# Context turns moved behind the first projections, second-batch context loads moved up, last sums signalled bank by bank

### What is the reference?

```python
x = x + cross_attention(layernorm(x), ctx, mask, Wq, Wk, Wv, Wo)   # 16 heads, 8 KV heads of 128; ctx 2 x 2048 x 512
x = x + state_space_mixer(layernorm(x), in_proj, conv, ..., out_proj)
x = x + moe_ffn(layernorm(x), gate_w, w1, w2, shared_w1, shared_w2)   # 16 experts, 6 per token, and a shared one
# layernorm has no scale: (x - mean) / sqrt(var + 1e-5)
# cross_attention: q = xn @ Wq; k, v = ctx @ Wk, ctx @ Wv; softmax(q k / sqrt(128)) v @ Wo
```

### What was edited?

Six pieces. The context turns of batch 0 no longer stand ahead of the normalised rows: two blocks stand in each of the units 0 to 7, on TensorE, ScalarE and VectorE alike. The query weights of each early unit are loaded ahead of the context load that used to precede them. The two batches of x have a semaphore each, and VectorE finishes the normalisation of the first before it takes up the second. For batch 1, four blocks instead of three are turned inside the first head's value stage, and the third and fourth context loads are issued ahead of the key, value and output weights; ScalarE does one softmax later and one output-weight split later there, with context splits between. The first key projection of batch 0 waits for all 16 blocks. The last step of the FFN signals after each of its four banks, VectorE adds each bank as it comes, and four half-row stores replace two.

```diff
-    EARLY_TURNS = 5
+    EARLY_TURNS = 6
...
             for b in range(BATCH):
-                sp.dma_start(t.x_res[:, b, :], x[b]).then_inc(x_in, 16)
+                sp.dma_start(t.x_res[:, b, :], x[b]).then_inc(x_in[b], 16)
+            load_wq(0)
             load_ctx(0, 0)
+            load_wq(1)
             load_ctx(0, 1)
-            load_wq(0)
+            load_wq(2)
             load_ctx(0, 2)
-            load_wq(1)
+            load_wq(3)
             load_ctx(0, 3)
-            load_wq(2)
-            load_wq(3)
...
                 if turning:
-                    load_ctx(1, 0)
-                    load_ctx(1, 1)
+                    for i in range(4):
+                        load_ctx(1, i)
                 load_wk(after + 1)
                 load_wv(after + 1)
+                if turning:
+                    load_ctx(1, 4)
+                    load_ctx(1, 5)
                 load_wo(2 * second)
                 if turning:
-                    for i in range(2, 2 * CH):
-                        load_ctx(1, i)
+                    load_ctx(1, 6)
+                    load_ctx(1, 7)
...
ScalarE
-            for i in range(4):
-                hi_ctx(0, i)
             hi_wq(0)
...
             for u in range(UNITS):
+                if u < 8:
+                    hi_ctx(0, 2 * u)
+                    hi_ctx(0, 2 * u + 1)
                 if u + 2 < UNITS:
                     hi_wq(u + 2)
-                if u < 6:
-                    hi_ctx(0, 4 + 2 * u)
-                    hi_ctx(0, 5 + 2 * u)
                 copy_q(u)
...
                 softmax(second, 0)
-                hi_wo(2 * first + 1 if after < HEADS else LAST - 1)
-                softmax(second, 1)
-                if after == KVH:
-                    for i in range(EARLY_TURNS - 2, SB - 2):
+                if after != KVH:
+                    hi_wo(2 * first + 1 if after < HEADS else LAST - 1)
+                    softmax(second, 1)
+                else:
+                    for i in range(EARLY_TURNS - 2, 7):
+                        hi_ctx(1, i)
+                    softmax(second, 1)
+                    hi_wo(2 * first + 1)
+                    for i in range(7, SB - 2):
                         hi_ctx(1, i)
...
VectorE: for each batch now moments, then rows; lo_ctx(0, i) as hi_ctx(0, i) above
...
TensorE: project_k
-                        pe.wait_ge(ctx_lo, SB * (h // KVH) + 4 * c + 4)
+                        pe.wait_ge(ctx_lo, SB * (h // KVH) + (4 * c + 4 if h else SB))
...
-            for i in range(4):
-                turn_ctx(0, i)
...
             for u in range(UNITS):
-                if u < 6:
-                    turn_ctx(0, 4 + 2 * u)
-                    turn_ctx(0, 5 + 2 * u)
+                if u < 8:
+                    turn_ctx(0, 2 * u)
+                    turn_ctx(0, 2 * u + 1)
                 project_q(u)
...
                     for i in range(EARLY_TURNS - 2, SB - 2):
                         turn_ctx(1, i)
-                        if i == 8:
+                        if i == 10:
                             project_out(first, 1)
...
FFN, end
             for b in range(BATCH):
-                sp.wait_ge(y_ready, 2 * b + 2)
-                sp.dma_start(out[b], t.x_res[:, b, :]).then_inc(stored, 16)
+                for h in range(2):
+                    at = slice(h * HALF, (h + 1) * HALF)
+                    sp.wait_ge(y_ready, 2 * b + h + 1)
+                    sp.dma_start(out[b][:, at], t.x_res[:, b, at]).then_inc(stored, 16)
...
-            dve.wait_ge(summed, STEPS)
             for b in range(BATCH):
                 for h in range(2):
+                    dve.wait_ge(summed, STEPS + 2 * b + h)
...
+                if at.r is None and at.phase == STEPS - 1:
+                    for n in range(2 * BATCH):
+                        accumulate_bank(pe, t, f, f.a_hi[:, at.par, :], f.a_lo[:, at.par, :], at.par, n, False,
+                                        True).then_inc(summed, 1)
```

More of the change, by code:

```diff
@@ L95, in attention_block @@
     UNITS = 2 * KVH
-    EARLY_TURNS = 5
+    EARLY_TURNS = 6
     LAST = 2 * HEADS - 1
-    x_in = sem("x_in")
+    x_in = [sem(f"x_in{b}") for b in range(BATCH)]
     ln_chain, ln_var, ln_std, ln_xn, ln_turned, ln_hi, ln_lo = (
@@ L470, in _ @@
                         hi_ctx(1, i)
-                elif after < HEADS:
+                if after != KVH and after < HEADS:
                     hi_k(after, range(3))
@@ L604, in add_out, with ln_rows @@
                     dve.tensor_tensor(t.x_res[:, b, at], OUT[n][:, :], t.x_res[:, b, at], ALU.add).then_inc(out_read, 1)
-            def ln_moments():
-                dve.wait_ge(x_in, 16 * BATCH)
+            def ln_rows():
                 for b in range(BATCH):
+                    dve.wait_ge(x_in[b], 16)
                     for n in range(2):
@@ L612, in ln_moments @@
                     dve.bn_aggr(t.meanvar[:, b, :], t.stats[:, b, :, :]).then_inc(ln_var, 1)
-            def ln_rows():
-                for b in range(BATCH):
                     dve.wait_ge(ln_std, b + 1)
@@ L629, in _ @@
             c_ln.link(dve.memset(t.eps[:, :], EPS))
-            ln_moments()
             ln_rows()
-            for i in range(4):
-                lo_ctx(0, i)
             lo_wq(0)
@@ L637, in _ @@
             for u in range(UNITS):
-                if u < 6:
-                    lo_ctx(0, 4 + 2 * u)
-                    lo_ctx(0, 5 + 2 * u)
+                if u < 8:
+                    lo_ctx(0, 2 * u)
+                    lo_ctx(0, 2 * u + 1)
                 if u + 2 < UNITS:
@@ L945, in project, with accumulate_bank @@
                              (t.xn_hi[:, k, :], t.xn_lo[:, k, :])) for k in range(KD)], True, True)
+def accumulate_bank(pe, t, f, hi, lo, s, n, first, last):
+    rows, at = slice(n // 2 * SEQ, (n // 2 + 1) * SEQ), slice(n % 2 * HALF, (n % 2 + 1) * HALF)
+    return split3(pe, t.bank[n][:, :], [((hi[:, rows], lo[:, rows]), (f.w_hi[:, s, 2, at], f.w_lo[:, s, 2, at]))], first, last)
 def accumulate(pe, t, f, hi, lo, s, first, last):
[L950 to L955, removed]
+    for n in range(2 * BATCH):
+        mm = accumulate_bank(pe, t, f, hi, lo, s, n, first, last)
     return mm
@@ L1663, in _ @@
             for b in range(BATCH):
-                sp.wait_ge(y_ready, 2 * b + 2)
-                sp.dma_start(out[b], t.x_res[:, b, :]).then_inc(stored, 16)
-            sp.wait_ge(stored, 16 * BATCH)
+                for h in range(2):
+                    at = slice(h * HALF, (h + 1) * HALF)
+                    sp.wait_ge(y_ready, 2 * b + h + 1)
+                    sp.dma_start(out[b][:, at], t.x_res[:, b, at]).then_inc(stored, 16)
+            sp.wait_ge(stored, 16 * 2 * BATCH)
         @block.gpsimd
@@ L1931, in add_up @@
                 pe.wait_ge(act_lo, at.times(1, 1))
-                accumulate(pe, t, f, f.a_hi[:, at.par, :], f.a_lo[:, at.par, :], at.par,
-                           at.r is None and at.phase == 0, at.phase == STEPS - 1).then_inc(summed, 1)
+                if at.r is None and at.phase == STEPS - 1:
+                    for n in range(2 * BATCH):
+                        accumulate_bank(pe, t, f, f.a_hi[:, at.par, :], f.a_lo[:, at.par, :], at.par, n, False,
+                                        True).then_inc(summed, 1)
+                else:
+                    accumulate(pe, t, f, f.a_hi[:, at.par, :], f.a_lo[:, at.par, :], at.par,
+                               at.r is None and at.phase == 0, False).then_inc(summed, 1)
             def body(at):
```

### Where does the old version spend its time?

One profiled execution on the slowest core, in us unless ns is written; L12 is line 12 of the kernel. 1 busy time (PEld: TensorE's weight loads), 2 busy tenths in 40 slices (PEclk: granted clock), 3 DMA queues, 4 the chain that ended last, 5 costly groups with the idle time before them and its releaser, 6 DMA issues. The chain is left out here.

```text
span 2017.7 us, 35207 instructions
## 1 busy us (share of the span) xinstructions
PE 1945.5 (96%) x13398; PEld 1793.0 (89%) x13398; DVE 1248.9 (62%) x2224; ACT 899.1 (45%) x1364; POOL 878.7 (44%) x448
## 2 busy tenths in 40 slices
PE   7999999789999997999999989999999999999998
PEld 6989889678989987899999889999999999999998
DVE  5353443435353456778787777666666666666664
ACT  4343443334343444555555544444444444444442
POOL 0111112001211212655556545666666666666664
PEclk9999999889999998999999989999999999999999
DMA  7311111121111123545488289999999999999990
GB/s 224 100 32 43 38 37 44 45 85 35 45 32 43 34 81 90 145 141 148 137 187 206 69 167 179 184 188 193 185 191 191 186 191 190 188 187 196 186 183 21
DMA packets 336308, 254.55 MB, mean 126 GB/s; under 512 B 52388, under 2 KB 327142, under 8 KB 336136
## 3 DMA queue, kind: packets, MB, share of 16 engines
q1 hardware_dynamic: 336136, 252.25, 59.8%
HBM read 251.14 MB, written 1.05 MB: 125 GB/s over the span
## 5 line engine op out<-in xcount | busy, mean ns | idle before, releaser
L1611 POOL TENSOR_TENSOR f_w_lo<-f_wt,f_w_hi 128x1024 fp32r<-128x1024 f32 x198 | 537.2, 2713 | 312.4 <-ACT f_w_hi L1607 308.3
L70 PE MATMUL bank<-t_xn_hi,f_w_hi 128*128 128x256 f32 (+1 forms) x2120 | 597.4, 282 | 5.3 <-issue 2.3
L71 PE MATMUL bank<-t_xn_lo,f_w_hi 128*128 128x256 f32 (+1 forms) x2120 | 594.0, 280 | 0.0
L72 PE MATMUL bank<-t_xn_hi,f_w_lo 128*128 128x256 f32 (+1 forms) x2120 | 593.6, 280 | 0.0
L70 PEld LDWEIGHTS bank<-t_xn_hi,f_w_hi 128*128 128x128 f32 (+1 forms) x2120 | 400.5, 189 | 12.0 <-issue 3.1
L71 PEld LDWEIGHTS bank<-t_xn_lo,f_w_hi 128*128 128x128 f32 (+1 forms) x2120 | 400.7, 189 | 5.0
L72 PEld LDWEIGHTS bank<-t_xn_hi,f_w_lo 128*128 128x128 f32 (+1 forms) x2120 | 400.3, 189 | 0.0
L1607 ACT ACTIVATE f_w_hi<-f_wt 128x1024 fp32r<-128x1024 f32 x297 | 314.0, 1057 | 81.2 <-DVE f_wt L1597 81.0
L1597 DVE STREAM_TRANSPOSE f_wt<-f_nat 128x512 f32<-128x512 f32 x396 | 245.7, 677 | 0.0
L1796 DVE TENSOR_TENSOR f_sgc<-bank,r_comb 128x256 f32<-128x256 f32 x99 | 42.0, 424 | 258.0 <-ACT bank L1712 253.5
L1712 ACT ACTIVATE bank<-bank 128x256 f32<-128x256 f32 x99 | 36.4, 368 | 337.0 <-PE bank L72 336.9
(11 more groups left out here) (304 smaller groups left out, 4180.3 us busy)
## 6 DMA issues: line engine op xcount, KB each, us to landing
f_nat<-in_L_ffn_w SPq DMA_DIRECT2D x352, 256.0 KB, 6.7
f_rows<-in_L_attn_in_proj_w SPq DMA_DIRECT2D x264, 128.0 KB, 2.9
m_nat_c<-in_L_attn_out_proj_w SPq DMA_DIRECT2D x32, 512.0 KB, 4.1
f_cols<-in_L_ffn_w SPq DMA_DIRECT2D x32, 512.0 KB, 11.2
f_rows<-in_L_ffn_w SPq DMA_DIRECT2D x32, 512.0 KB, 11.4
a_w_nat<-in_L_xattn_Wo SPq DMA_DIRECT2D x31, 512.0 KB, 3.7
f_cols<-in_L_ffn_w SPq DMA_DIRECT2D x32, 384.0 KB, 8.5
f_nat<-in_L_ffn_shared_w SPq DMA_DIRECT2D x44, 256.0 KB, 6.5
```

The costliest lines, as they stand in the source:

```text
L70: pe.matmul(out, sh, mh, start=first and i == 0, stop=False)
L71: pe.matmul(out, sh, ml, start=False, stop=False)
L72: mm = pe.matmul(out, sl, mh, start=False, stop=last and i == n - 1)
L1611: return eng.tensor_tensor(f.w_lo[:, at.par, w, :], f.wt[:, at.par, w, :], f.w_hi[:, at.par, w, :].bitcast(F32), ALU.subtract)
```

### How long did it take before?

| what | before |
| --- | --- |
| median of 3 runs | 2017.38 us |
| the profiled execution's own time | 2019.76 us |
| its span | 2017.7 us |
| granted TensorE clock, mean | 0.981 |
| TensorE busy | 1945.5 us (96%) |
| VectorE busy | 1248.9 us (62%) |
| ScalarE busy | 899.1 us (45%) |
| GpSimd busy | 878.7 us (44%) |

### Did it help?

New time over old: 1.0020, so close to no change.

The changed kernel took 2021.46 us (median of 14 runs) against 2017.26 us for the kernel before (14 runs): ratio 1.0020, 95% interval 1.0012 to 1.0028, so it is 4 us slower. The profiled execution took 2022.61 us, its span is 2020.5 us against 2017.7, TensorE's mean granted clock is 0.981 in both, and TensorE is busy 1949.2 us.

A forecast was written before the change was run, and what follows sets the result against it. The prediction took TensorE to bound the kernel, busy 96% of the span. Start 2, middle 6 and end 1.9 us summed to about 10 us gained: 2007.5 us, range 2003 to 2013.5.

The forecast's parts named there:

- TensorE bounds the kernel, so only its idle time counts: Whole kernel: TensorE is busy 96% of the span, so a change pays by the TensorE idle time it removes.
- The first projection starts 4.4 us sooner, of which 3.5 stay: Start: without four context splits ahead, the first projection starts 4.4 us sooner; 3.5 us kept, as eight turns come later.
- 1.5 us off, because the last block is turned two units later and the key projection may wait: Start: last context block turned in unit 7, first key weights loaded later, key projection behind unit 8 may wait; 1.5 us lost.
- Query weights holding ScalarE: Start: query weights behind turns might hold ScalarE and TensorE 1.5 us in each of eight units; 12 us lost, near 2021.
- Middle: 6 us gained: Second batch's context turns: earlier loads remove a 6.98 us TensorE wait, a held split costs 3 us; net 6 us gained.
- End: 1.9 us gained: End of the FFN: three of four adds, 2.48 us after the last matmul before, run under the matmuls; 1.9 us saved.

### Why was the prediction wrong?

The forecast was 2007.5 us, a gain of 10; measured were 2021.46 us, 4 us slower than before. The main cause is the order of loads at the start. One queue issues all loads in order. The change turned the context blocks two units later (a unit is one of the 16 query projections) and left the loads from unit 4 on in their old order. Query weights stand there behind context and key loads that wait for turned blocks, so they now came late, held ScalarE, and through it TensorE. The same order had done no such harm before: the tenth query weights were issued at 42.64 us and ScalarE waited 0.28 us for them; in the changed kernel they were issued at 49.92, and it waited 5.64 us.

That start costs 8.9 us: with it put back alone, the kernel took 2013.43 us (ratio to the kernel before 0.9976, against 1.0020 with it). With five query loads moved up in the queue and the rest of the change kept, the kernel took 2008.66 us, against 2018.01 for the kernel before in the same set of runs.

- *TensorE bounds the kernel, so only its idle time counts.* Right, if the half clock behind an idle stretch is counted with it: the loss at the start is nearly all waits of TensorE and half clock behind them.
- *The first projection starts 4.4 us sooner, of which 3.5 stay.* Right. It started 4.9 us sooner. After unit 1 the lead was 5.5 us, but four blocks fewer had been turned; at 0.4 us a block (eight transposes, two blocks, took 0.8) 3.9 us of it were real.
- *1.5 us off, because the last block is turned two units later and the key projection may wait.* This step failed; it was the only charge against the start in the sum. The wait was 4.08 us, and the 12 matmuls behind it then ran at half clock and took 5.3 us instead of 2.7, which makes 6.7 us in place of 1.5. Nor was the lateness of the key weights' own load the reason: the tenth query weights stood behind them in the queue, and ScalarE splits those first. With that one load moved ahead, the wait and the slow clock went and the kernel gained 6.5 us.
- *Query weights holding ScalarE* is the other step that failed: the sum put this hold at nothing. It stood in the forecast only as the way to the other side, at 12 us and 2021 us. That way came about: units 2 to 6 lost 5.7 us (the lead of 5.5 us became a lag of 1.0; 0.8 of that are two more blocks turned), 3.7 of it idle TensorE and the rest mostly half clock. With the query weights ahead of the context rows the kernel gained 5.9 us. The price of 12 us was about the sum of both holds, 5.7 here and about 7 at the key weights, but it was not eight equal holds. That the 2021 us were met so closely is partly luck: the measured time also holds the 3.9 us won ahead of the loss and, in the profile, 1.5 us lost further on, which that sum did not have. The chance of 3% given to a slower kernel was far too small for a queue order that could be read in the diff.
- *Middle: 6 us gained.* Right in mechanism; the size is less sure. In the two profiles the second batch's context turns take 5.2 us less (88.4 us instead of 93.6), half of it idle time and half a higher granted clock. The profiles of the four kernels that differ at the start alone have 86.1 to 86.9 us. By the medians, though, the middle and the end together bring only 4.6 us with the start put back, where 7.9 were forecast; what a usual run gains in the middle stays open. The wait of 6.98 us for a context load went; the new one, for a split held behind a softmax and an output-weight split, was 2.02 us where 3 were charged. But loads still came 1.4 us late twice, and from 400 to 420 us the granted clock averaged 0.76 (0.66 before).
- *End: 1.9 us gained.* Right: 1.8 us from the adds under the matmuls, and 0.7 more behind them, where the last store is half as large. From the FFN's last product to the end of the span it is 8.7 us in all five profiles with the new end, and 11.2 before.
- The 1.5 us lost between the middle and the end stood in no part of the forecast. The mixer alone took 2 us more: from its first transpose to its last 378.5 us; the trace of the kernel before and the four of the experiments have 376.5 to 376.8, also those with the whole start or the middle and end of the change in them. The granted clock goes with it: over the first 50 us of this stretch it averages 0.80 in the changed kernel's trace, 0.86 in that of the kernel before and 0.83 to 0.86 in the four others. So the loss is not shown to come with the change, and what made the clock lower in that one trace stays open.

### What carries over to other kernels?

When work is moved later, look at every load that waits for that work, and at every load behind it in the same issuing queue: those move later too, though nothing in their own conditions changed. Then follow the engine that consumes them in order, because a late operand there also holds what stands behind it, here a context split and the key weights' split. Issue first what has its condition already met, and put the load that must wait last.

The Trainium skill, page "DMA: Bandwidth & Descriptors", section "Anatomy of one DMA — SWDGE (gpsimd) path", says that a wait on a semaphore happens at the issuing sequencer before dispatch, and that the DMA engines never wait themselves. That section describes GpSimd's path, and the loads here are SyncE's. The traces agree on the first point for SyncE's queue: in the changed kernel the tenth query weights were issued at 49.92 us, behind the key weights' wait, and their split began at 55.20; issued ahead of that wait, their split began at 50.28. What the DMA engines themselves wait for, no run here shows.

### What did the runs show of the hardware?

Even a short gap was followed by the lower clock: TensorE was idle for 2.05 us up to 32.65, the granted clock in the next 4.4 us averaged 0.61, and in most of them the matmuls of 256 columns came every 0.21 us instead of 0.12. Not every gap of that length did it: behind TensorE's 1.89 us of waiting up to 21.01 in the kernel before, the clock of the next 6 us was 1.00. A late operand can thus cost more than its wait.

GpSimd and VectorE slowed each other. In the changed kernel GpSimd's split of the value weights ran beside VectorE's cast of the mask:

```profile
57.44 2.29 DVE L524 CAST a_mask_bias<-a_mask_raw 128x2048 bf16<-128x2048 uint8 x1
...
58.60 2.26 POOL L282 TENSOR_TENSOR a_wv_lo<-a_kv_nat,a_wv_hi 128x512 fp32r<-128x512 f32 x1
```

and with the tenth query weights loaded ahead they did not meet:

```profile
52.50 1.22 DVE L524 CAST a_mask_bias<-a_mask_raw 128x2048 bf16<-128x2048 uint8 x1
...
54.88 1.30 POOL L282 TENSOR_TENSOR a_wv_lo<-a_kv_nat,a_wv_hi 128x512 fp32r<-128x512 f32 x1
```

Each lost about 1 us. With the query weights put ahead of the context rows instead, the two met again and took 2.29 and 2.26 us. The Trainium skill, page "SBUF — State Buffer", section "Who interferes with whom", says that a cast on VectorE can take the port pair that it shares with GpSimd, and that whichever is issued first holds the pair for its whole instruction while the other waits. The times nearly fit: GpSimd's split of the key weights ran from 57.14 to 58.64, and the cast ended 1.09 us behind it, at 59.73; the split of the value weights ended 1.13 us behind the cast. Alone they took 1.22 and 1.30 us.
